# The held-back feed-forward chunk: making the next-to-last batch's second chunk inside the last batch of a decoder layer

**Profiler page.** How to read it: one execution, slowest core, us unless ns; L and a number is a source line. 1 busy time by engine, 2 the same in 40 slices (tenths; PEclk the granted TensorE clock), 3 DMA queues, 4 the chain that set the end, 5 groups by cost and what they waited for, 6 DMA issues and landing times.

```text
span 417.5 us, 8032 instructions
## 1 busy us (share of the span) xinstructions
PE 396.0 (95%) x2982; PEld 319.3 (76%) x2982; DVE 284.6 (68%) x608; ACT 208.0 (50%) x535; POOL 159.9 (38%) x160
## 2 busy tenths in 40 slices
PE   8997999899999999999999999999999996988996
PEld 7766778677698778877699777877799775756795
DVE  5977931879769972788769972688859934355273
ACT  1574731587444741577334741486443741198240
POOL 5562780378312511368411420377611510056000
PEclk9999999999999999999999999999999998999999
DMA  7985421312001301242001300341000300220000
GB/s 222 361 304 148 132 84 44 108 28 70 3 8 55 98 2 47 68 120 65 2 6 52 101 2 27 101 105 45 0 2 27 125 2 2 95 85 0 2 2 25
DMA packets 33446, 28.90 MB, mean 69 GB/s; under 512 B 18688, under 2 KB 28032, under 8 KB 33152
## 3 DMA queue, kind: packets, MB, share of 16 engines
q1 hardware_dynamic: 33408, 28.40, 21.9%
HBM read 19.21 MB, written 5.24 MB: 59 GB/s over the span
## 4 chain that ended last, share of the span: by engine, by line
PE 60%; DVE 20%; ACT 7%; issue 7%; POOL 4%; DMA 1%; POOLq 0%; DVEq 0%; ACTq 0%
PE ps L573 13%; PE ps L446 11%; PE ps L637 7%; PE ps L516 7%; ACT prob L1188 4%; DVE mx L875 3%; PE ps L455 3%; PE ps L559 3%; PE ps L537 3%; PE ps L653 3%; POOL prob L1084 3%; DVE total L889 2%; DVE rope L845 2%; PE ps L612 2%; PE ps L498 2%
## 5 line engine op out<-in xcount | busy, mean ns | idle before, releaser
L1084 POOL TENSOR_TENSOR prob<-prob,inv 128x512 f32<-128x512 f32 x80 | 83.0, 1042 | 89.5 <-DVE inv L895 89.3
L446 PE MATMUL ps<-xnT,wqk_sb 128*128 128x256 f32 x320 | 77.4, 384 | 0.7 <-DVE rope L845 0.4
L446 PEld LDWEIGHTS ps<-xnT,wqk_sb 128*128 128x128 f32 x320 | 57.8, 190 | 11.2 <-issue 4.6
L1188 ACT ACTIVATE prob<-ps,mx 128x128 f32<-128x128 f32 (+1 forms) x128 | 53.1, 435 | 15.5 <-DVE mx L873 13.4
L1077 POOL TENSOR_TENSOR qs<-rope 128x512 f32<-128x512 f32 x32 | 40.7, 1273 | 43.0 <-DVE rope L845 39.0
L1198 ACT ACTIVATE pT<-ps 128x512 f32<-128x512 f32 x80 | 48.0, 604 | 13.4 <-PE ps L516 13.1
L516 PE MATMUL ps<-ident_sb,prob 128*128 128x128 f32 x320 | 48.9, 277 | 3.9 <-POOL prob L1084 3.7
L845 DVE TENSOR_TENSOR rope<-ps,trig_sb 64x512 f32<-64x512 f32 x70 | 48.2, 688 | 0.9
L516 PEld LDWEIGHTS ps<-ident_sb,prob 128*128 128x128 f32 x320 | 37.0, 140 | 11.7 <-POOL prob L1084 7.2
L1060 POOL TENSOR_TENSOR rstd<-vareps,power 128x1 f32<-128x1 f32 x24 | 13.2, 553 | 77.6 <-DVE vareps L824 77.4
L873 DVE TENSOR_REDUCE mx<-ps 128x2 f32<-128x512 f32 (+1 forms) x48 | 32.7, 689 | 12.7 <-PE ps L498 12.1
(11 more groups left out here) (126 smaller groups left out, 691.7 us busy)
## 6 DMA issues: line engine op xcount, KB each, us to landing
k<-kx SPq DMA_DIRECT2D x32, 128.0 KB, 2.9
q<-qx SPq DMA_DIRECT2D x32, 128.0 KB, 2.5
vb<-v_sb SPq DMA_DIRECT2D x42, 64.0 KB, 2.1
wqk_sb<-in_wqk SPq DMA_DIRECT2D x4, 512.0 KB, 6.8
work<-in_wgu SPq DMA_DIRECT2D x4, 512.0 KB, 8.8
wo_sb<-in_wo SPq DMA_DIRECT2D x1, 2048.0 KB, 14.5
vb<-v_sb SPq DMA_DIRECT2D x36, 32.0 KB, 2.6
wd_sb<-in_wd SPq DMA_DIRECT2D x1, 1024.0 KB, 6.7
```

The lines of the kernel that those rows point to most:

```text
L446: mm = pe.matmul(o[:, half, :], wqk_sb[:, k, g, half, :], xnT[:, 0, k, :], start=(k == 0), stop=(k == KT - 1))
L1084: pool.tensor_tensor(p, p, inv[:, i % ND, 0:g].unsqueeze(2).broadcast_to([P, g, 512 // g]), ALU.mult).then_inc(s_norm, 1)
L1188: ins = act.activation(prob[:, i % ND, h * k:(h + 1) * k], ps[:, BANK_S + i % 2, h * k:(h + 1) * k], ACT.Exp, bias=mx[:, i % ND, h:h + 1], ...
```

**Timings so far.**

- time, median of 3: 419.29 us (419.14 to 420.71)
- profiled execution: 419.28 us, span 417.5 us
- granted TensorE clock, mean: 0.995
- TensorE matmul busy: 396.0 us (95%)
- VectorE busy: 284.6 us (68%)
- ScalarE busy: 208.0 us (50%)
- GpSimd busy: 159.9 us (38%)
- share of the chain that ended last: PE 60%, DVE 20%, ACT 7%, issue 7%, POOL 4%

**Reference program.**

```python
x = x + attn(layernorm(x))            # 32 heads, 8 KV heads of 64, rotary, window of 32 keys back
x = x + cross_attn(layernorm(x), ctx) # 16 heads of 16, keys and values from ctx[:, :256], causal
h = silu(layernorm(x) @ w_gate) * (layernorm(x) @ w_up)     # 256 -> 1024
g = h.reshape(B, S, 256, 4)           # of each four neighbours the two largest in magnitude are kept
h_sparse = (g * top2_mask(abs(g))).reshape(B, S, 1024)
x = x + h_sparse @ w_down             # 1024 -> 256;   B, S, D = 4, 256, 256
```

**Change tried.**

`HELD` is batch 2, the last but one. Its chunk 1 is no longer made at its end. In the last batch the gates of that chunk come between the two window projections, its ups after the second, its products after the second normalisation, its selection in `held_step` as one small step per cross unit, and its sum after cross units 13 and 14 and after the cross output. Chunk 0 of batch 2 is still made at the end of batch 2, but it is selected after the last batch's window units and summed in part before the last cross queries and in part among the cross units, into the same bank as chunk 1; one addition to the rows takes both. Some `idle` calls are removed or replaced. The last batch has its own order of bank uses, its split queries are kept in the buffers of the split keys, and the held chunk lives in buffers of the rotary step and of the window outputs. The functions `compare`, `keep`, `pair_sums` and `rank_sums` are the steps of the old `sparsify`, one by one.

```diff
-IDLE_UNITS = {13: 1, 14: 1}
-IDLE = {"window_out": 5, "transposes": 1, "values": 1, "cross_out": 4, "gates": 1, "ranks": 3, "last": 1}
+IDLE = {"values": 1, "transposes": 1, "gates": 1, "ranks": 3, "last": 1}
+
+HELD_FIRST = {2: (1, 2), 4: (3,)}
+HELD_SECOND = {13: (0,), 14: (1,)}
...
+HELD = B - 2
+LAST_USES = [("wo0", 0), ("wo1", 0), ("ln20", 2), ("xq0", 1), ("up10", 2), ("ln21", 0), ("late", 1), ("xq1", 0), ("out0", 2),
+             ("out1", 2), ("ln3", 0), ("down", 1)]
+ORDER = [o for o in ORDER if o[1] != B - 1 and o[:2] != ("down", HELD)]
+ORDER += [(u, HELD if u == "up10" else B - 1, k) for u, k in LAST_USES]
 PLACE = {(u, b): (k, sum(o[2] == k for o in ORDER[:n])) for n, (u, b, k) in enumerate(ORDER)}
-FFN_ORDER = [(u, b) for b in range(B) for u in FFN_USES]
+FFN_ORDER = [(u, b) for b in range(B) for u in FFN_USES if not (b == HELD and u.endswith(("10", "11")))]
+
+n = FFN_ORDER.index((FFN_USES[0], B - 1))
+FFN_BANKS = [(o, i % NF) for i, o in enumerate(FFN_ORDER[:n])]
+FFN_BANKS += [(("gate10", HELD), 0), (("gate11", HELD), 1), (("up11", HELD), 2)]
+FFN_BANKS += [(o, i % NF) for i, o in enumerate(FFN_ORDER[n:])]
...
+        q2p = [[t[:].rearrange("p k s -> p (k s)").rearrange("p (t g n) -> p t g n", t=TT, g=HG)
+                for t in ((x3_hi, x3_lo) if b + 1 < B else k2p)] for b in range(B)]
...
-        hidden = [work[:, 0:4, :], work[:, 8:12, :]]
-        mag = work[:, 12:16, :]
+
+        of_rope = [rope[:, k].rearrange("p a c s -> p (a c) s") for k in range(2)]
+        hidden = [[work[:, 8:12, :], of_rope[0]] if b == HELD else [work[:, 0:4, :], work[:, 8:12, :]] for b in range(B)]
+        mags = [[work[:, 12:16, :], of_rope[1] if b == HELD else work[:, 12:16, :]] for b in range(B)]
...
+        held_bf = first_out[:].rearrange("p c r n -> p (c r n)").bitcast(BF16).rearrange("p (k s) -> p k s", s=S)
+        held_beats, held_part, held_wins = held_bf[:, 0:6, :], held_bf[:, 6:10, :], held_bf[:, 10:14, :]
...
+                if b == B - 1 and NQB <= i < NQB + 2:
+                    wait_drained(pe, f"gate1{i - NQB}", HELD)
...
-                window_out(b, 1, pair=0)
+                    window_out(b, 1, pair=0)
+                else:
+                    for j in range(2):
+                        gate_up(HELD, 1, j, ("gate",))
                 cross_norm(b, 0, n)
-                window_out(b, 1, pair=1)
+                for p in range(1 if more else 0, 2):
+                    window_out(b, 1, pair=p)
                 cross_q(b, 0)
...
-                    idle(IDLE["window_out"])
+                    for j in range(2):
+                        gate_up(HELD, 1, j, ("up",))
                 cross_norm(b, 1, n)
                 if more:
                     rope_group("k1", b, QG + 1, halves=(0,))
                 else:
-                    idle(IDLE["transposes"])
+                    down(HELD, 0, (0,))
                 cross_q(b, 1)
...
+                        if i in HELD_FIRST:
+                            down(HELD, 0, HELD_FIRST[i])
...
-                    if i in IDLE_UNITS and not more:
-                        idle(IDLE_UNITS[i])
+                    if i in HELD_SECOND and not more:
+                        down(HELD, 1, HELD_SECOND[i])
...
-                    idle(IDLE["cross_out"])
-                    transpose_norm("ln3", b, 3 * b + 3)
-                    idle(IDLE["gates"])
+                    down(HELD, 1, (2, 3))
+                    transpose_norm("ln3", b, 3 * b + 3, (0,))
+                    idle(IDLE["transposes"], BANK_S)
+                    transpose_norm("ln3", b, 3 * b + 3, (1,))
+                    idle(IDLE["gates"], BANK_S)
...
+                for c in range(1 if b == HELD else FC):
                     for j in range(2):
                         gate_up(b, c, j)
-                if more:
+                if b == HELD:
+                    for i in range(HEAD):
+                        unit_scores(b + 1, i)
+                elif more:
                     unit_scores(b + 1, 0)
                     unit_scores(b + 1, 1)
...
+            def held_step(i):
+
+                if 1 <= i < 4:
+                    compare(HELD, 1, (i - 1,))
+                if i == 4:
+                    pair_sums(HELD, 1, held_beats, held_part)
+                if i == 5:
+                    rank_sums(HELD, 1, held_beats, held_part, held_wins)
+                if 6 <= i < 10:
+                    if i == 6:
+                        dve.wait_ge(s_wins, FC * HELD + 2)
+                    keep([held_wins[:, j, :] for j in range(4)], HELD, 1, (i - 6,))
...
-                elif b:
-                    add_out("down", b - 1, b - 1)
                 if b:
-                    sparsify(b - 1, 1)
+                    sparsify(b - 1, 1 if more else 0)
...
+                    for j in range(2):
+                        chunk_values(HELD, 1, j)
...
+                    if i == NQB and b and not more:
+                        for j in range(2):
+                            magnitudes(HELD, 0, j)
...
+                        if t == 0:
+                            for j in range(2):
+                                gate(HELD, 1, j)
                     cross_norm(b, t)
+                    if not more and t == 1:
+                        magnitudes(HELD, 1, 0)
                     cross_queries(b, t)
+                    if not more and t == 1:
+                        magnitudes(HELD, 1, 1)
```

More of the change, by code:

```diff
@@ L92 @@
 ORDER = [("v1", 0, k) if u == "late" and b == 0 else (u, b, k) for u, b, k in ORDER]
-PLACE = {(u, b): (k, sum(o[2] == k for o in ORDER[:n])) for n, (u, b, k) in enumerate(ORDER)}
-FFN_ORDER = [(u, b) for b in range(B) for u in FFN_USES]
+HELD = B - 2
[3 more added lines that the diff above has]
+ORDER += [(u, HELD if u == "up10" else B - 1, k) for u, k in LAST_USES]
+PLACE = {(u, b): (k, sum(o[2] == k for o in ORDER[:n])) for n, (u, b, k) in enumerate(ORDER)}
+FFN_ORDER = [(u, b) for b in range(B) for u in FFN_USES if not (b == HELD and u.endswith(("10", "11")))]
[3 more added lines that the diff above has]
+FFN_BANKS += [(o, i % NF) for i, o in enumerate(FFN_ORDER[n:])]
+FFN_PLACE = {o: (NM + k, sum(l == k for _, l in FFN_BANKS[:i])) for i, (o, k) in enumerate(FFN_BANKS)}
 def ring_use(name, b):
[L99 to L102, removed]
+    return PLACE[name, b] if (name, b) in PLACE else FFN_PLACE[name, b]
 def cross_heads(j):
@@ L153, in build @@
         x3_lo = sb("x3_lo", [P, KT, S], F32R)
-        q2p = [t[:].rearrange("p k s -> p (k s)").rearrange("p (t g n) -> p t g n", t=TT, g=HG)
-               for t in (x3_hi, x3_lo)]
         rope = sb("rope", [P, 2, 2, 2, S])
@@ L348, in cross_queries @@
                 for part in range(2):
-                    sp.dma_start(qx[part, t], q2p[part][:, t].bitcast(F32).rearrange("p g n -> p (g n)")).then_inc(s_qx, 16)
+                    sp.dma_start(qx[part, t], q2p[b][part][:, t].bitcast(F32).rearrange("p g n -> p (g n)")).then_inc(s_qx, 16)
                 sp.wait_ge(s_qx, 32 * n)
-                if b:
+                if b == 0:
+                    sp.wait_ge(s_wlo, WCHUNKS)
+                elif b - 1 != HELD:
                     wait_filled(sp, "down", b - 1)
-                else:
-                    sp.wait_ge(s_wlo, WCHUNKS)
                 for c in range(4):
@@ L503, in ffn_banks_free @@
             def ffn_banks_free(b):
-                for use in FFN_USES[-NF:]:
+                for use in (FFN_USES[:4] if b - 1 == HELD else FFN_USES)[-NF:]:
                     wait_drained(pe, use, b - 1)
@@ L547, in cross_values @@
                 if j == 0:
+                    if b == B - 1:
+                        wait_drained(pe, "up11", HELD)
                     wait_drained(pe, "xv", before(b))
@@ L623, in cross_out, with gate_up @@
                 mm.then_inc(filled(f"out{t}", b), 1)
-            def gate_up(b, c, j):
-                for w, name in enumerate(("gate", "up")):
+            def gate_up(b, c, j, parts=("gate", "up")):
+                for name in parts:
+                    w = ("gate", "up").index(name)
                     use = f"{name}{c}{j}"
@@ L642, in down @@
             def down(b, c, lanes=range(4)):
-                apart = c and b + 1 < B
-                use = ("late", b + 1) if apart else ("down", b)
+                apart = c and b < HELD
+                use = ("late", b + 1) if apart or b == HELD else ("down", b)
                 if 0 in lanes and (apart or not c):
@@ L652, in down @@
                     for t in range(TT):
-                        mm = pe.matmul(half_banks(*use)[:, t, :], hidden[c][:, j, t * P:(t + 1) * P],
+                        mm = pe.matmul(half_banks(*use)[:, t, :], hidden[b][c][:, j, t * P:(t + 1) * P],
                                        wd_sb[:, c * 4 + j, :], start=((apart or not c) and t == 0 and j == 0),
-                                       stop=((c or b + 1 < B) and j == 3), skip_group_check=True)
-                if 3 in lanes and (c or b + 1 < B):
```

(91 more changed lines are left out.)

**Estimate beforehand.** At the join TensorE's gates and ups and VectorE's selection were taken to alternate as limits. Terms -6.4 - 12.5 + 6.8 (some -12), with 1.5 and 1 us back, gave about -9.5 us: 409.8 us, range 406.8 to 413.5.

**After the run.** New time over old: 0.9886, so faster.

The changed kernel takes 415.2 us (414.97 to 415.27, four runs) against 420.0 us for the kernel before (419.14 to 421.05, four runs): a ratio of 0.9886, 95% interval 0.9863 to 0.9908. It is 4.8 us faster by the medians, and outside the forecast range of 406.8 to 413.5 us. The profiled execution took 414.97 us with a span of 413.2 us, 4.3 us less than before's 417.5.

The account below looks back on a forecast made before the run.

Parts of the forecast that it names:

- The forecast 6.4 us: Join of batches 2 and 3: the last batch's first maximum follows chunk 0's products at about 311.5 us, 6.4 us earlier.
- the standstill of 6.8 us at the first window projection: Last batch, first window projection: TensorE's wait from 341.4 us during the held chunk's selection goes, 6.8 us.
- The second wait: After the second window projection: 2.1 us of five idle calls and about 2 us of waiting go.
- The new gates, ups and one lane of the sum: TensorE around the window projections: 5.9 us of gates and ups and 0.9 us for one sum lane are added.
- a clock loss: Eight projection matmuls at 348.2 us, at granted clock 0.88: the loss of 1.6 us goes.
- VectorE's added steps: Cross units: 5.2 us of compare, rank and keep steps between the maxima give back 1.5 us.
- the table switch and the silus: ScalarE ahead of the queries: one more function table switch and two more silus give back 1 us.
- the sums that stand in for idle calls: Other idle matmuls are swapped for sums of like length: no gain.
- The rival that would have made it slower: Window units: clock low from 312 us, VectorE pacing cross units; up to 12 us back, 421.5 us; slower by over 0.5%: 0.03.

**Why the prediction was wrong.**

The direction was right; the size was not. Forecast were 9.5 us, measured 4.8 (415.2 against 420.0 us) and 4.3 by the spans of the profiled executions, which the sums below go by.

**Main cause of the measured gain: the join of the last two batches.** Chunk 1's 48 matmuls and chunk 0's selection no longer stand ahead of the last batch's first maximum, which comes at 311.19 us instead of 317.95. The forecast 6.4 us were 6.8, though the maximum waits there for TensorE's scores and not, as forecast, for VectorE's products. 6.7 us are still there at the end of the window units. With 14 idle matmul calls (6.0 us) put in the place of the 48 matmuls the kernel took 420.45 us, as much as before: the whole gain hangs on this start.

**The step that failed: the standstill of 6.8 us at the first window projection.** The prediction said that TensorE stood still from 341.4 to 348.2 us while VectorE selected the held chunk. The chain that ended last left TensorE at 341.4 us for ScalarE and VectorE, and that was read as idleness. TensorE's own timeline of the kernel before has a unit's transposes, eight projection matmuls and two units' values up to 345.8 us, with one wait of 0.81 us among them, and one wait of 2.44 us behind them. When the selection was moved out of the way in the kernel before, with nothing else changed, 0.80 us of that wait remained and the kernel took 417.4 us against 420.25, a ratio of 0.9936 (0.9921 to 0.9950), where the reading promised 8.4 us.

**The second wait was counted twice.** The prediction took off 2.1 us for the five idle calls and 2 us more for waiting behind them. The idle calls lay inside the normalisation of the second projection, which held TensorE's next needed matmul from 358.22 to 360.76 us in the chain: 2.5 us in all. TensorE's timeline of the kernel before has the ten idle matmuls there and only 0.39 us of waiting behind them:

```profile
358.04 2.32 PE L681 MATMUL ps<-trig_sb,ident_sb 128*128 128x256 f32 x10
360.76 0.41 PE L436 MATMUL ps<-ident_sb,xn 128*128 128x128 f32 x2 [0.39 <-DVE xn L832]
```

The new gates, ups and one lane of the sum cost 6.75 us (3.04, 2.85 and 0.86 in the chain), as forecast (6.8). From the last window unit's values to the first cross scores the kernel before takes 17.6 us and the changed one 16.4: 1.2 us won where the prediction had 5.7. The standstill (2.4 for 6.8 us) and the second wait (2.5 for 4.1) take 6.0 us from it; some 1.4 us came back in small pieces, the largest an idle call of 0.6 us ahead of the last cross queries that the prediction had not taken off, and a clock loss of 1.9 instead of 1.6 us.

**The give-back was 3.6 us, not 2.5, and of another make.** Forecast were 1.5 us for VectorE's added steps and 1 us for the table switch and the silus. The 1.5 was right: with VectorE's selection steps cut to one column each, the time from the fifth to the last maximum in the cross units is 1.56 us less than with the steps in and the clock held at 1.00 (10.07 against 11.63 us). There are two more table loads than before, not one: silu's at 339.80 us beside TensorE's gates, and the exponential's of 1.28 us at 355.96 us. The second delays the first exponential by 0.7 us and is then absorbed in the main, since the fifth unit waits for the second tile's queries from memory, up to 1.63 us once the rest is out of the way. What had no term at all was TensorE's clock inside the cross units: behind waits of 1.17 and 0.78 us for ScalarE the granted clock is 0.57 of full speed from 360 to 364 us, a mix of its two levels (1.2 and 2.4 GHz), and it falls again behind 370 us. Filling those waits with three idle calls, or loading the table early, kept it at 1.00 in the profiled executions and gave 1.2 us either way (413.96 and 413.97 us). A last 0.5 us went between the last maximum and the last chunk's gates (10.85 us before, 11.31 after), where the sums that stand in for idle calls are a little longer than those: 0.97 for 0.54 us in the first place. The prediction had called that even.

The rival that would have made it slower, a clock that falls at the start of the window units for 20 us, did not come: every stretch from 310 to 350 us shows 1.00. On TensorE's clock, the Trainium skill ("TensorE: Matmul & The Clock Gate", Part 1) says that a hardware monitor sets it by how busy the engine has been lately. That agrees with 1.00 in the stretches where idle calls filled the waits and 0.66 where nothing did in the changed kernel. But the waits alone do not decide it: the kernel with the join filled by idle calls waited 1.17 and 0.77 us at the same place, unfilled, and held 1.00 in its profiled execution, and the kernel with steps of one column did so with 0.84 and 0.78 us. Why the clock falls in one execution and not in another is open.

**What to carry to other kernels.**

A chain of what ended last tells who released whom, not who was idle: before a wait is taken off the bill, read the timeline of the engine that is said to wait, and do not add filler to the wait that it fills. Work moved from a join into a pipeline of short units has three prices there: its own time, its collisions with the engine that shares its path to memory, and, in some executions, the clock of a matmul engine that waits in small pieces. A cheap edit that fills those small waits was worth as much here (1.2 us) as moving a visible 1.28 us instruction out of the way.

**What the runs showed of the hardware.**

Some of VectorE's instructions with two SBUF inputs were held until a GpSimd normalisation was over. In the changed kernel a 256-column step of 0.28 to 0.42 us took 1.12 to 1.26 us in three places where GpSimd's 1.04 us multiplication had begun first; a maximum, which reads PSUM, kept its 0.69 us at 372.89 us inside GpSimd's multiplication of 372.24 to 373.38 us. GpSimd's own multiplications took 1.13 to 1.21 us instead of 1.04 where a VectorE step was under way as they began. The Trainium skill ("SBUF — State Buffer", SBUF: two separate sides) says that the two engines share one port pair, given to whichever starts first for a whole instruction, against VectorE instructions with two SBUF inputs too. By that rule, the trace agrees.

Changing ScalarE's function table cost it 1.28 us and nothing more. At the change to the exponential the instruction ahead ended at 355.94 us, the load began at 355.96 us and the exponential at 357.26 us; at the change to silu these times are 339.78, 339.80 and 341.09 us. The Trainium skill ("ScalarE: Activation LUTs", What ACT_TABLE_LOAD costs) has 1.28 us for the load and 1.38 us for a drain beside it, 2.66 us in all. The load agrees; the drain is not in this trace, and the measurement decides.

The same program ran with and without the low clock. With the selection steps cut to one column, the exponential's table loaded early and three idle calls in TensorE's waits, four executions took 412.45 us at a mean clock of 1.0 and 413.56 to 414.07 us at 0.995 to 0.996. A difference of a microsecond between kernels that wait in small pieces needs several executions.
